# Set-up of a four-stage transformer kernel: another order of its pieces, and inputs laid out as tiles

### What is the reference?

```python
# x: (2, 512, 128); everything is float32
x = x + moe(x, cond)                 # L0: 8 routed experts (top 2), one shared
x = x + attn1(x, bias_16x512x512)    # L1: 16 heads of 64, one key/value head, null key, causal
x = x + attn2(x)                     # L2, L3: the same with l2-normed q, k and a bias
x = x + attn3(x)                     #         table from an MLP over relative positions
# moe
scores = softmax((x @ wt.T + repeat(g @ wg.T, s)) / 2); topk_w, topk_idx = top_k(scores, 2)
topk_w = topk_w / topk_w.sum(-1, keepdims=True)
y_all = einsum('etm,emh->eth', leaky(x @ w_gate[e]) * (x @ w_up[e]), w_down)
y = (y_all[topk_idx] * topk_w).sum(1) + leaky(x @ sw_gate) * (x @ sw_up) @ sw_down
# bias of L2 and L3, one MLP each
h = silu(ln(pos @ w0 + b0, g0)); h = silu(ln(h @ w1 + b1, g1)); h = h @ w2 + b2
# attention
sim = q @ k.T + bias (causal, with the null key); out = ln((softmax(sim) @ v) @ Wo, g_out)
```

### What was edited?

Inputs are arranged on the host so that a partition's part of a tile is contiguous, and several loads become one: `x` is two loads of four tiles each, gate and up weights are two loads (chunks 0 and 1, then 2 to 4), the router's four tables are two loads, `w_down` is one, and the position MLP's eight loads are four. Waits are split accordingly. In VectorE's stream the position rows come first, their statistics after the first expert product, and the router's argument and softmax stay behind the second. The second stage of the position MLP moves: statistics, shift, normalisation, transposes and SiLU now stand among the last expert chunks and the first tile's queries, ahead of step 0; only the last matmul and the table stay in step 0. `null_table(0)`, a sum over 64 columns, is moved behind the first tile's statistics and normalisation; `gate_up` of chunk 2 of the second half comes ahead of the first tile's transpose.

```diff
@@ SyncE
-            for b in range(BATCH):
-                sp.dma_start(x_res[:].rearrange("p (r b) c -> p r b c", b=BATCH)[:, :, b, :],
-                             d["x"][b].rearrange("(r p) c -> p r c", p=P)).then_inc(x_in, 16)
-            for to, routed, shared in ((w_gate, "w_gate", "sw_gate"), (w_up, "w_up", "sw_up")):
-                sp.dma_start(to[:, 0:PAIRS, :].rearrange("h k (e m) -> h (k e) m", e=2),
-                             d[routed].rearrange("e h m -> h e m")).then_inc(expert_in, 16)
-                sp.dma_start(to[:, PAIRS, :], d[shared]).then_inc(expert_in, 16)
-            for to, name in ((w_t, "wt_t"), (w_g, "wg_t"), (g_col, "cond_t")):
-                sp.dma_start(to[:], d[name]).then_inc(route_in, 16)
+            for half in range(2):
+                tiles = slice(STEPS // 2 * half, STEPS // 2 * (half + 1))
+                sp.dma_start(x_res[:, tiles, :], d["x_tiles"][:, tiles, :]).then_inc(x_in[half], 16)
+            for part, chunks in enumerate((slice(0, 2), slice(2, CHUNKS))):
+                sp.dma_start(w_gate_up[:, chunks], d["w_gate_up"][:, chunks]).then_inc(expert_in[part], 16)
+            sp.dma_start(token_router[:], d["token_router"]).then_inc(route_in, 16)
+            sp.dma_start(given_router[:], d["given_router"]).then_inc(route_in, 16)
...
@@ GpSimd
             input_rstd(Step(None, 1))
+            position_rstd(1)
             for g in range(GROUPS):
                 queries_ones(Step(None, 0), g)
-            position_rstd(1)
@@ ScalarE
-            for i, name in enumerate(("w0", "b0", "b1")):
-                act.dma_start(m_rows[:, i].rearrange("p l c -> p (l c)"), rows(d[name])).then_inc(mlp_in, 16)
-            act.dma_start(m_cols[:], d["m_cols"]).then_inc(mlp_in, 16)
-            act.dma_start(pos[:], d["pos"]).then_inc(mlp_in, 16)
-            for to, name in ((m_w1, "w1"), (m_w2, "w2")):
-                act.dma_start(to[:], d[name].rearrange("l c n -> c l n")).then_inc(mlp_in, 16)
+            act.dma_start(m_small[:], d["m_small"]).then_inc(mlp_in, 16)
             act.dma_start(m_b2[:], d["b2_t"]).then_inc(mlp_in, 16)
+            act.dma_start(m_rows_flat, rows(d["m_rows"])).then_inc(mlp_in, 16)
+            act.dma_start(m_w1_flat, d["m_w1"]).then_inc(mlp_in, 16)
...
             leaky(0)
             leaky(1)
-            act.wait_ge(mlp_in, MLP_LOADS)
-            normalize_positions(0)
             act.wait_ge(router_arg, 1)
             act.activation(route[:, 1], route[:, 0], ACT.Exp, scale=0.5).then_inc(router_exp, 1)
             leaky(2)
+            act.wait_ge(mlp_in, MLP_LOADS)
+            normalize_positions(0, 0)
+            leaky(3)
+            normalize_positions(0, 1)
+            leaky(4)
             position_silu(0, 0)
-            leaky(3)
-            position_silu(0, 1)
-            leaky(4)
             leaky(5)
             for i in range(2):
                 coefficients_t(i)
+            position_silu(0, 1)
...
             leaky(CHUNKS + 1)
-            act.activation(spare, ident[:, 0:1], ACT.Exp)
             input_t(first)
+            leaky(CHUNKS + 2)
             raw_queries(first, 0)
             raw_queries(first, 1)
-            for j in range(CHUNKS + 2, 2 * CHUNKS):
+            for j in range(CHUNKS + 3, 2 * CHUNKS):
                 leaky(j)
-            for g in range(GROUPS):
-                queries_t(first, g)
+            for l in range(2):
+                normalize_positions(1, l)
+                for g in (2 * l, 2 * l + 1):
+                    queries_t(first, g)
+            for l in range(2):
+                position_silu(1, l)
+            act.activation(spare, ident[:, 0:1], ACT.Exp)
...
@@ in step 0
-                    elif h == 1:
-                        normalize_positions(1)
-                    elif h == 4:
-                        for l in range(2):
-                            position_silu(1, l)
@@ VectorE
             first = Step(None, 0)
+            position_rows()
             gate_times_up(0)
-            position_shift(0)
+            position_stats()
             gate_times_up(1)
             router_argument()
             router_softmax()
+            position_shift(0)
             gate_times_up(2)
...
             position_hidden()
-            dve.tensor_scalar(k_split[:, 1, 1], ident[:, 0:DH], 0.0, None, ALU.mult)
-            null_table(0)
             add_experts(0)
             input_stats(first)
+            dve.tensor_scalar(k_split[:, 1, 1], ident[:, 0:DH], 0.0, None, ALU.mult)
             gate_times_up(CHUNKS + 1)
             input_norm(first)
             add_experts(1)
+            null_table(0)
             add_experts(2)
...
             null_scores(first)
+            position_stats()
             gate_times_up(CHUNKS + 3)
             input_norm(Step(None, 1))
             gate_times_up(CHUNKS + 4)
+            position_shift(1)
             add_experts(3)
             for j in range(PAIRS, 2 * PAIRS):
                 times_weights(j)
-            position_stats()
             null_columns()
...
                     if layer == 0 and s == 0:
-                        if h == 0:
-                            position_shift(1)
-                        if h == 7:
+                        if h == 5:
                             for l in range(2):
                                 position_table(l)
@@ TensorE
             gate_up(0)
             gate_up(1)
             router()
+            pe.wait_ge(expert_in[1], 16)
             gate_up(2)
-            pe.wait_ge(mlp_in, MLP_LOADS)
-            positions_t(0)
             gate_up(3)
             gate_up(4)
+            pe.wait_ge(mlp_in, MLP_LOADS)
+            positions_t(0, 0)
             gate_up(5)
+            positions_t(0, 1)
             coefficients_t()
...
             down(0)
             down(1)
+            gate_up(CHUNKS + 2)
...
-            gate_up(CHUNKS + 2)
             keys_t(first, None)
...
             spread(PAIRS + 3)
+            positions_t(1, 0)
             for g in range(2, GROUPS):
                 queries_t(first, g, None)
+            positions_t(1, 1)
             for s in range(STEPS // 2, STEPS):
                 down(s)
...
-                        if layer == 0 and h == 3:
-                            positions_t(1)
-                        if layer == 0 and h == 6:
                             for l in range(2):
                                 position_table(l)
```

More of the change, by code:

```diff
@@ L71 @@
 LATE_LOADS = 16 * 7
-MLP_LOADS = 16 * 8
+MLP_LOADS = 16 * 4
 WARM = 3
@@ L266, in build @@
         y_c = sb("y_c", [P, DIM])
[L269 to L272, removed]
+        token_router = sb("token_router", [P, 2, EXPERTS])
+        given_router = sb("given_router", [GDIM, EXPERTS + BATCH])
+        w_t, rank8 = token_router[:, 0, :], token_router[:, 1, :]
+        w_g, g_col = given_router[:, 0:EXPERTS], given_router[:, EXPERTS:EXPERTS + BATCH]
         g_rep = sb("g_rep", [GDIM, BATCH, P])
@@ L275, in build @@
         best = sb("best", [P, 4, STEPS])
-        pos = sb("pos", [P, ROWS])
-        m_cols = sb("m_cols", [P, 4])
-        m_w2 = sb("m_w2", [P, 2, HEADS])
+        m_small = sb("m_small", [P, ROWS + 4 + 2 * HEADS])
+        pos, m_cols = m_small[:, 0:ROWS], m_small[:, ROWS:ROWS + 4]
+        m_w2 = m_small[:, ROWS + 4:].rearrange("p (l n) -> p l n", l=2)
         m_b2 = sb("m_b2", [HEADS, 2])
@@ L293, in build @@
         m_act = scratch[:, 3584:4608].rearrange("p (s c) -> p s c", s=STEPS)
[L294 to L297, removed]
+        w_gate_up = scratch[:, 4608:5888].rearrange("p (k i c) -> p k i c", k=CHUNKS, i=2)
+        w_gate, w_up = w_gate_up[:, :, 0, :], w_gate_up[:, :, 1, :]
+        w_down = scratch[:, 5888:6528].rearrange("p (k c) -> p k c", k=CHUNKS)
+        m_rows_flat, m_w1_flat = scratch[:, 6528:7296], scratch[:, 7296:7552]
+        m_rows = m_rows_flat.rearrange("p (i l c) -> p i l c", l=2, i=3)
+        m_w1 = m_w1_flat.rearrange("p (l c) -> p l c", l=2)
         pair_sel = scratch[0:2 * EXPERTS, 7552:8064]
@@ L311, in build @@
         scores_ps, probs_t_bank, av_bank, misc = bank[0:2], bank[2:4], bank[4:6], bank[6:8]
-        ident_in, x_in, consts_in, route_in, expert_in, mlp_in = (sem(n) for n in (
-            "ident_in", "x_in", "consts_in", "route_in", "expert_in", "mlp_in"))
+        ident_in, consts_in, route_in, mlp_in = (sem(n) for n in (
+            "ident_in", "consts_in", "route_in", "mlp_in"))
+        x_in = [sem("x_in0"), sem("x_in1")]
+        expert_in = [sem("expert_in0"), sem("expert_in1")]
         warm_made, down_in, late_in, m_shift_ready = (sem(n) for n in (
@@ L386, in _ @@
             sp.dma_start(ident[:], d["ident"]).then_inc(ident_in, 16)
-            for b in range(BATCH):
-                sp.dma_start(x_res[:].rearrange("p (r b) c -> p r b c", b=BATCH)[:, :, b, :],
-                             d["x"][b].rearrange("(r p) c -> p r c", p=P)).then_inc(x_in, 16)
```

(78 more changed lines are left out.)

### What did one profiled run look like?

The page is one execution under the profiler, slowest core; times in us unless marked ns, Lnnn a source line. Parts: engine busy times, 40 slices in busy tenths (PEclk is TensorE's granted clock), DMA queues, the critical chain, the costliest instruction groups (busy, mean ns, idle before and its releaser), DMA issues.

```text
span 654.9 us, 13852 instructions
## 1 busy us (share of the span) xinstructions
PE 613.3 (94%) x4190; PEld 458.7 (70%) x4190; DVE 492.6 (75%) x1758; ACT 473.8 (72%) x1345; POOL 322.3 (49%) x388
## 2 busy tenths in 40 slices
PE   6988889999999999898999999999898999999997
PEld 2557667777787778666777777777666677777775
DVE  3665377786776967888888797777888888788764
ACT  1523687878768687678877868787778976878763
POOL 3142254355344253687666455362777666546200
PEclk8898999999999999999999999999999999999999
DMA  6820315999987001500000000000000000000000
GB/s 136 225 80 2 94 36 155 174 105 216 197 121 258 2 2 36 223 3 1 1 1 2 1 2 2 2 1 2 1 2 5 6 6 2 6 6 0 6 2 8
DMA packets 26919, 34.81 MB, mean 53 GB/s; under 512 B 4816, under 2 KB 15440, under 8 KB 26848
## 3 DMA queue, kind: packets, MB, share of 16 engines
q1 hardware_dynamic: 21424, 25.01, 11.6%
q10 hardware_dynamic: 5424, 8.93, 10.7%
HBM read 25.03 MB, written 8.91 MB: 52 GB/s over the span
## 4 chain that ended last, share of the span: by engine, by line
PE 69%; ACT 12%; DVE 8%; issue 8%; SPq 1%; DMA 1%; POOL 0%; POOLq 0%; DVEq 0%; ACTq 0%
PE bank L1223 55%; PE bank L1409 11%; ACT probs L701 4%; DVE probs L1036 2%; ACT probs_t L715 2%; ACT q_stack L684 2%; PE bank L1451 1%; ACT o_t L692 1%; DVE o_t L1073 1%; ACT q_raw L675 1%; DMA bias<-in_sw_up 1%; PE bank L1457 1%; ACT xn_t L663 0%; ACT bias L626 0%; DVE neg_max L1036 0%
## 5 line engine op out<-in xcount | busy, mean ns | idle before, releaser
L1036 DVE CUSTOM_DVE_ANT_0 probs<-bank,bias,neg_null 128x128 f32<-128x128 f32 (+3 forms) x384 | 202.8, 547 | 88.2 <-PE bank L1223 82.7
L701 ACT ACTIVATE probs<-probs,neg_max 128x128 f32<-128x128 f32 (+3 forms) x384 | 215.7, 565 | 50.8 <-DVE neg_max L1036 49.0
L715 ACT COPY probs_t<-bank 128x512 f32<-128x512 f32 (+2 forms) x240 | 122.7, 513 | 73.5 <-PE bank L1409 72.9
L1223 PE MATMUL bank<-keys,q_stack 128*128 128x128 f32 (+3 forms) x384 | 153.8, 412 | 1.7 <-issue 1.3
L1409 PE MATMUL bank<-ident,probs 128*128 128x128 f32 x960 | 152.4, 273 | 0.8 <-ACT probs_t L715 0.3
L1223 PE MATMUL bank<-probs_t,values 128*64 128x256 f32 x960 | 124.8, 389 | 11.9 <-DVE o_t L1073 6.9
L1409 PEld LDWEIGHTS bank<-ident,probs 128*128 128x128 f32 x960 | 116.1, 140 | 18.7 <-issue 2.4
L1223 PE MATMUL bank<-keys,q_ones 128*128 128x128 f32 (+3 forms) x384 | 119.2, 322 | 0.0
L1223 PEld LDWEIGHTS bank<-probs_t,values 128*64 128x64 f32 x960 | 61.0, 136 | 48.9 <-issue 19.8
L1223 PEld LDWEIGHTS bank<-keys,q_stack 128*128 128x128 f32 x384 | 73.6, 192 | 29.6 <-issue 25.5
L1223 PEld LDWEIGHTS bank<-keys,q_ones 128*128 128x128 f32 x384 | 73.3, 191 | 10.8 <-issue 10.8
(11 more groups left out here) (156 smaller groups left out, 886.3 us busy)
## 6 DMA issues: line engine op xcount, KB each, us to landing
rel_bias<-m_bias ACTq DMA_DIRECT2D x2, 4096.0 KB, 48.2
bias<-rel_bias SPq DMA_DIRECT2D x2, 4096.0 KB, 14.3
bias<-in_attn_bias SPq DMA_DIRECT2D x1, 4096.0 KB, 40.4
bias<-in_attn_bias SPq DMA_DIRECT2D x1, 3072.0 KB, 28.7
bias<-in_attn_bias SPq DMA_DIRECT2D x1, 2048.0 KB, 9.5
bias<-in_attn_bias SPq DMA_DIRECT2D x1, 1024.0 KB, 12.1
w_q<-in_w_q SPq DMA_DIRECT2D x1, 1024.0 KB, 5.3
x_res<-in_x SPq DMA_DIRECT2D x2, 256.0 KB, 6.6
```

Source lines behind the costliest of these rows:

```text
L701: act.activation(probs[:, i % RING, cols], probs[:, i % RING, cols], ACT.Exp, bias=neg_max[:, s % BATCH, h:h + 1], scale=-1.0, accum_out=s ...
L715: act.copy(probs_t[:, i % T_RING, 0:n * w], probs_t_bank[i % 2][:, 0:n * w]).then_inc(copied_scalar, 1)
L1036: dve.tensor_tensor_reduce(probs[:, i % RING, cols], scores_ps[i % 2][:, cols], part[:, h, :], -1.0, neg_null[:, s % BATCH, h:h + 1], ALU. ...
L1223: return pe.matmul(to, stationary, moving, start=start, stop=stop, skip_group_check=True)
```

### How fast was the old version?

| | us |
|---|---|
| median of 3 executions | 657.1 (653.84 to 658.11) |
| profiled execution | 656.72 |
| its span on the core | 654.9 |
| busy: PE / DVE / ACT / POOL | 613.3 / 492.6 / 473.8 / 322.3 |
| start of the first expert matmul | 12.11 |
| start of the first score matmul of step 0 | 61.82 |

### What was expected?

The first 80 us were taken as a chain through loads, VectorE's router and TensorE's expert matmuls, its savings reaching the end nearly whole. 4 + 4 + 2 + 6 - 4 = 12 us less gave 645 us, 8 in 10 between 638 and 651.

### What happened to the run time?

Faster: a run takes 0.59% less time than it did.

| | before | after |
|---|---|---|
| median, us (10 executions each) | 656.91 (653.84 to 658.11) | 652.43 (648.62 to 654.06) |
| ratio to before, 95% interval | | 0.9941 (0.9921 to 0.9962) |
| span of the profiled execution | 654.9 | 650.6 |
| first expert matmul | 12.11 | 8.29 |
| router's coefficients reach TensorE | 31.26 | 24.84 |

The account below looks back on a forecast made before the run.

Parts of the forecast that it names:

- experts start earlier: Kernel start: expert matmuls wait for the last weight load until 12.11 us; fewer, larger loads start them near 8, 4 us earlier.
- router's coefficients, beyond the start: Set-up: router freed of position statistics, exponential of eight normalisations, expert chunks of transposes; about 4 us more, coefficients near 23.
- first tile, sum of null products out of the chain: Before the first tile's transpose: 1.13 us sum goes behind its normalisation, an expert chunk fills the gap; 2 us together.
- step 0 without ScalarE's position work: Step 0: ScalarE loses 7.0 us of normalisation, SiLU and table loads, during which exponentials stood still; counted as 6 us.
- charge for that work ahead of step 0: Ahead of step 0: two transpose sets of 1.06 us, query copies behind a 3.17 us normalisation; 4 us lost.
- the way to the other side: Bytes hardly earlier; query copies also wait for statistics, power and shift: 8 us lost against 6 won, 659 us; no separate chance.

Follow-up runs that it names:

- the filled kernel: The changed kernel plus two unused 512-column matmuls where TensorE idles before the second spread of the second expert half; 647.61 us, ratio 0.9881 to the kernel before.

### Why was the prediction wrong?

The forecast was 645 us, 12 us less; the kernel took 652.4, 4.5 less. The direction was right and the size was not. Its sum was four gains and one charge. Read off the two profiled executions:

| step of the forecast | forecast | measured |
|---|---|---|
| experts start earlier (12.11 to 8.29) | 4 | 3.8 |
| router's coefficients, beyond the start (31.26 to 24.84) | 4 | 2.6 |
| first tile, sum of null products out of the chain (lead of 6.4 at the coefficients, 7.2 at the second half's first spread) | 2 | 0.8 |
| step 0 without ScalarE's position work (22.5 to 19.9 us from its first to its last score group) | 6 | 2.6 |
| charge for that work ahead of step 0 (lead 7.2 to 1.5) | -4 | -5.6 |
| sum | 12 | 4.2 |

**The main cause of the small gain**, as the two traces show it, is the move of the position MLP's second stage ahead of step 0. The forecast counted it as 6 - 4 = 2 us of gain; between the two traces it was 2.6 - 5.6, a loss of 3.0. These are 5.0 of the 7.8 us that are missing. Two steps of the forecast failed in it. The gain of 6 us in step 0 took nearly all of ScalarE's busy time for time that TensorE waited. And the charge of 4 us had counted transposes and a queue of copies, but neither a wait for VectorE, which was 1.93 us, nor the clock: the 10.2 us behind this wait ran at a granted clock of 0.50 (1.2 GHz), with about 3.5 us more in step 0.

The executions put less on the move. With it undone and the rest of the change kept, the ratio to before was 0.9926 (0.9902 to 0.9950), against 0.9941 (0.9921 to 0.9962) with it. So the move lost 1.0 us, which the intervals cannot tell from nothing, where a gain of 2 was forecast; and the rest of the change gave 4.9 us, where 4 + 4 + 2 were. In its trace that kernel was 6.8 us ahead at the second half's first spread and 3.2 in the span: low stretches of the clock came there too, at 46.6 to 54 us and from 80 us on.

Two unused matmuls in the gap, which shorten no wait, kept the clock at 1.00 throughout the trace: the work from the gap to the first score took 9.5 us instead of 13.6 and the next stretch in step 0 5.6 instead of 7.2, together 5.7 us. Over the executions the kernel with them had a ratio to before of 0.9881 (0.9850 to 0.9912), the changed kernel 0.9941 (0.9921 to 0.9962) and, timed a second time, 0.9939 (0.9911 to 0.9967): 0.6% or about 4 us. The mean granted clock was 0.994 to 1.000 in the four executions with the two matmuls and 0.986 to 0.995 in the twenty of the changed kernel. The 5.7 us compare a typical execution with the fastest of four; between the fastest executions of the two kernels the first score was 0.9 us apart (57.15 and 56.26).

Not all of this is an error of the forecast, because the kernel that it started from had low stretches in the same places: about 3.5 us ahead of the first score and 3.3 in step 0. I estimate their cost at 1.8 us (transposes and down products of 1.66, 1.16 and 1.49 us that took 1.11, 0.61 and 0.83 at the full clock) and 0.4 us (step 0 took 22.5 us, and 22.1 at the full clock with the same stage in it). That leaves 5.7 - 2.2, some 3.5 of the 7.8 us, to the clock. Over the whole span the changed kernel was not held lower than the one before: 0.990 against 0.987, since the kernel before also had the low clock at 12 to 17 and 20 to 24 us. The change freed that early part and lost time in a later one.

The Trainium skill (TensorE: Matmul & The Clock Gate, Part 1: The HAM clock gate) says that the engine is held at the lower clock by default and that activity releases it. The full clock of the filled kernel agrees with that. Taken alone as "no idle time, no fall" it would not agree: with the second stage back in step 0, TensorE was busy 3.54 of the 3.60 us ahead of 46.6 us, and the clock fell all the same.

**The wait** came out of an order that I had read as a gain only. VectorE's 2.4 us of second-stage statistics used to run behind the second half's spreads, where the down projections kept TensorE going. They now stand ahead of the expert products of the last two chunks, and the shift, which waits for 1.65 us of GpSimd's power, stands ahead of the sum that releases the second spread. Leaving statistics and shift out removed the gap and brought the first score from 60.28 to 54.74 us. The forecast had named statistics, power and shift only as the way to the other side, ahead of the query copies and with 8 us lost. They were what TensorE waited for, but at the second spread, and 5.6 us were lost. The normalisation ahead of the query copies, which I had charged, did not matter as long as the clock was high: the filled kernel shows one wait of 0.36 us for it.

**Step 0** lost 7.0 us of ScalarE work, as said, but that work had not held up TensorE for 6. Most of it ran while TensorE did the second tile's projections and the transposes. With the clock at 1.00 in both, step 0 takes 22.1 us with the stage in it and 18.2 without, so 3.9 at best: three waits for ScalarE of 1.74 (for SiLU), 0.88 and 0.17 us, and two sets of transposes. Against the kernel before it was 2.6, because in the changed kernel 1.6 went to the clock, where the two table matmuls took 3.21 us instead of 1.89, and before only 0.4 had.

**The loads** did what was forecast: 3.8 us at the start. On their own, in the old order, they brought the start 2.7 us forward in the trace, and the 3.3 us that they won at the coefficients were all there at the first score; over the executions the ratio to before was 0.9969 (0.9947 to 0.9991), 2 us.

**The router** gave 2.6 us instead of 4 because I had the statistics of the first stage out of its way, and they are not. They stand between the first and the second expert product, and the router's argument stands behind the second. VectorE after, around them:

```profile
10.63 2.17 DVE L809 SCALAR_TENSOR_TENSOR bias<-bias,m_small 128x128 f32<-128x128 f32 x8
12.83 0.69 DVE L877 TENSOR_TENSOR probs<-bias,bank 128x512 f32<-128x512 f32 x1
13.44 1.64 DVE L792 BATCH_NORM_STATS2 m_stats<-bias 128x6 f32<-128x128 f32 x8
15.11 0.64 DVE L795 BATCH_NORM_AGGREGATE m_mv<-m_stats 128x2 f32<-128x6 f32 x8
15.79 0.17 DVE L797 TENSOR_SCALAR m_var<-m_mv 128x8 f32<-128x8 f32 x1
15.87 0.68 DVE L877 TENSOR_TENSOR probs<-bias,bank 128x512 f32<-128x512 f32 x1
16.47 0.17 DVE L831 COPY best<-bank 128x16 f32<-128x16 f32 x1
```

TensorE had finished the router's matmuls at 14.22 us (13.61 and 0.61), and VectorE took them up at 16.47. A part of the 2.6 us did not come from the new order: the expert matmuls at the start (eight records of the trace) took 6.12 us before, mostly at a granted clock of 0.50, and 3.70 after, at 1.00. With the new loads alone, in the old order, they also took 3.70, and from the start to the coefficients it was 18.5 us instead of 19.2, which is 0.6 us.

**The first tile** gave 0.8 instead of 2: the sum of null products, 1.13 us in the chain, had stood beside a wait for TensorE's down projection. From the coefficients to the first expert sum it took 7.9 us before and 7.5 after. The expert chunk now ahead of the tile's transpose ended 0.5 us after its input was ready.

What stays open is what sets the length of a low stretch. Two executions of the changed kernel, with the same wait, had 10.2 and about 3.5 us of it, and spans of 650.6 and 647.1. No run here tells why, nor why the clock fell without such a gap where the second stage was back in step 0, or in the kernel before, whose TensorE was busy from 50 us to the fall at about 54.5 us but for 0.06 us. So it is shown that the two matmuls in the gap raise the clock and shorten the time; that the wait as such makes it fall is not shown. With statistics and shift left out, and no such wait, two of four executions had a mean clock of 0.997 and two of 0.989. Eight traces are too few to say how often each case comes.

### What carries over to other kernels?

When work is moved into a stretch that the bottleneck engine used to run through without a stop, look for the instruction that releases that engine next and count what now stands ahead of it in its own engine's stream, waits for third engines included. Read the granted clock per stretch, in the kernel before as well, ahead of summing TensorE's durations: here the work behind one wait of 1.9 us took 4.1 us less up to the first score when the gap was filled. ScalarE work removed from a stage is worth the waits that it ended there, not its busy time: 2.8 us of waits here for 7.0 of work.

### What was not expected of the hardware?

Two matmuls whose result nobody reads made a kernel about 4 us faster (0.9881 against 0.9941 of the kernel before); in the trace the granted clock was 1.00 where it had been 0.50. A low stretch also followed 3.6 us in which TensorE was busy for 3.54. Low stretches differed between executions of one program: 10.2 and 3.5 us at the same place, with spans 3.5 us apart, and about 6 us between the fastest and the slowest of its ten executions (648.93 to 654.80). A single profile can stand for either, so its execution time is to be compared with the median first.
